# Criss-cross attention on eight cores: transposed lines set apart, two transfers moved forward and cut up, and the last four row groups written out

**Trace summary.** The page is one execution under the profiler, slowest core; times in us unless marked ns, Lnnn a source line. Parts: engine busy times, 40 slices in busy tenths (PEclk is TensorE's granted clock), DMA queues, the critical chain, the costliest instruction groups (busy, mean ns, idle before and its releaser), DMA issues.

```text
span 516.5 us, 10814 instructions; the slowest of 8 cores (514.2 to 516.5 us)
## 1 busy us (share of the span) xinstructions
PE 485.8 (94%) x3074; PEld 367.3 (71%) x3074; DVE 312.5 (60%) x621; ACT 195.2 (38%) x557; POOL 219.9 (43%) x268
## 2 busy tenths in 40 slices
PE   2999999999999999975999999999999999999996
PEld 1766666666666666634888878888888888887884
DVE  0255555444545555556767686767776777768672
ACT  0434343433334333462444244424442444234420
POOL 1222221222222222254744755475656665566560
PEclk9999999999999999996999999999999999999999
DMA  7999999999999998966465586557755775568222
GB/s 190 317 333 338 288 300 288 296 289 293 287 315 287 297 296 254 322 197 162 164 167 166 157 246 185 157 168 226 206 156 177 196 206 174 181 175 237 91 83 81
DMA packets 26767, 115.53 MB, mean 224 GB/s; under 512 B 3262, under 2 KB 3262, under 8 KB 16606
## 3 DMA queue, kind: packets, MB, share of 16 engines
q1 hardware_dynamic: 26710, 114.83, 74.1%
HBM read 81.20 MB, written 33.55 MB: 222 GB/s over the span
## 4 chain that ended last, share of the span: by engine, by line
PE 90%; ACT 3%; DVE 3%; issue 2%; DMA 2%; SPq 0%; ACTq 0%; DVEq 0%
PE ps_y L806 12%; PE ps_y L917 11%; PE ps_y L919 11%; PE ps_y L918 11%; PE ps_z L865 11%; PE ps_t L907 6%; PE ps_y L799 6%; PE ps_t L873 6%; PE ps_p L851 3%; PE ps_z L890 3%; PE ps_z L892 3%; PE ps_z L891 3%; PE ps_e L835 2%; PE ps_e L830 2%; DMA tiles<-x_rows 2%
## 5 line engine op out<-in xcount | busy, mean ns | idle before, releaser
L431 POOL TENSOR_TENSOR x_lo<-tiles,x_hi 128x512 fp32r<-128x512 f32 x64 | 82.6, 1294 | 105.4 <-ACT x_hi L518 105.3
L425 POOL COPY qk_own<-qk_row 64x128 f32<-64x128 f32 x128 | 51.5, 402 | 172.4 <-DVE qk_row L594 159.6
L917 PE MATMUL ps_y<-wv_hi,t_hi 128*128 128x512 f32 x256 | 105.9, 414 | 0.0
L919 PE MATMUL ps_y<-wv_hi,t_lo 128*128 128x512 f32 x256 | 100.4, 392 | 0.0
L918 PE MATMUL ps_y<-wv_lo,t_hi 128*128 128x512 f32 x256 | 99.8, 390 | 0.0
L525 ACT ACTIVATE t_hi<-ps_t 128x512 fp32r<-128x512 f32 x64 | 38.1, 595 | 148.8 <-PE ps_t L907 148.7
L671 DVE COPY x_turned<-ps_t 128x512 f32<-128x512 f32 x40 | 27.7, 691 | 107.8 <-PE ps_t L873 107.8
L437 POOL TENSOR_TENSOR xb<-tiles,gbv 128x512 f32<-128x512 f32 x64 | 82.6, 1292 | 1.2 <-DVE ost L706 1.2
L706 DVE SCALAR_TENSOR_TENSOR ost<-ps_y,scale,xb 128x512 f32<-128x512 f32 x64 | 48.0, 750 | 45.0 <-PE ps_y L919 43.7
L806 PE MATMUL ps_y<-tiles,wqk 128*128 128x256 f32 x256 | 65.6, 400 | 0.0
L676 DVE TENSOR_TENSOR t_lo<-ps_t,t_hi 128x512 fp32r<-128x512 f32 x64 | 44.1, 689 | 26.8 <-ACT t_hi L525 26.6
(11 more groups left out here) (65 smaller groups left out, 712.0 us busy)
## 6 DMA issues: line engine op xcount, KB each, us to landing
tiles<-x_rows SPq DMA_DIRECT2D x31, 1024.0 KB, 10.3
row_sums<-ost SPq DMA_DIRECT2D x64, 256.0 KB, 8.0
tiles<-x_cols SPq DMA_DIRECT2D x16, 1024.0 KB, 9.4
tiles<-row_sums SPq DMA_DIRECT2D x15, 1024.0 KB, 8.3
out<-ost SPq DMA_DIRECT2D x15, 1024.0 KB, 6.1
x_lines_in<-x_lines SPq DMA_DIRECT2D x16, 512.0 KB, 9.2
x_lines_in<-x_lines SPq DMA_DIRECT2D x16, 256.0 KB, 8.8
tiles<-x_rows SPq DMA_DIRECT2D x4, 256.0 KB, 8.0
```

Of the source, the lines that this page charges most:

```text
L425: nc.gpsimd.tensor_copy(own[half_rows(odd), g.n * PAIRS + pair], new[half_rows(pair), odd]).then_inc(own_ok, 1)
L431: nc.gpsimd.tensor_tensor(x_lo[:, r, :], x_col(c, r), f32(x_hi[:, r, :]), ALU.subtract).then_inc(xcl_ok, 1)
L917: nc.tensor.matmul(bank, t_hi[:, r, l], wv_hi[:, ck, :], start=ck == 0, stop=False)
L919: last = nc.tensor.matmul(bank, t_lo[:, r, l], wv_hi[:, ck, :], start=False, stop=ck == CK - 1)
```

**Timings so far.**

- median of three runs: 517.36 us
- the profiled execution, its own time: 518.06 us
- its span on the slowest core: 516.5 us
- PE busy: 485.8 us (94%)
- DVE, ACT, POOL busy: 312.5, 195.2, 219.9 us
- DMA read and written: 81.20 MB and 33.55 MB
- chain that ended last, PE's share: 90%

**Task.**

```python
q = jnp.einsum('oc,bchw->bohw', Wq, x) + bq[None, :, None, None]
k = jnp.einsum('oc,bchw->bohw', Wk, x) + bk[None, :, None, None]
v = jnp.einsum('oc,bchw->bohw', Wv, x) + bv[None, :, None, None]
energy_H = jnp.einsum('bchw,bciw->bhwi', q, k)
energy_H = jnp.where(diag, -jnp.inf, energy_H)
energy_W = jnp.einsum('bchw,bchj->bhwj', q, k)
attn = jax.nn.softmax(jnp.concatenate([energy_H, energy_W], axis=-1), axis=-1)
out = jnp.einsum('bciw,bhwi->bchw', v, attn_H) + jnp.einsum('bchj,bhwj->bchw', v, attn_W)
return gamma[0] * out + x
```

**Patch.**

- In a pass of the row loop the two or three transposed lines of a group no longer stand together: one comes between the two projections, one behind them, and the third behind the transposed exponentials.
- Wv (1 MB) was loaded whole in pass 25 and split in passes 28 and 29. It is now loaded in four pieces in passes 5 to 8, and split in passes 10 to 13. The first column tile (1 MB) goes in four pieces into the buffer that Wv has left, in passes 14 to 17, and is split in passes 19 to 22. The other column tiles keep their ring, and tiles 2 and 3 are requested after the last row group.
- The biases of q and k and gamma come with the weights of q and k in one transfer, and the bias of v comes already repeated over 128 partitions.
- The last four row groups are written out by hand. The column energies of group 0 and the transposed row statistics now come before the row sums of groups 30 and 31, the energies of column group 1 after the first two column sums, and VectorE copies the last row pair of q and k in GpSimd's place.

```diff
-WV_AT = NR - 7
-COLS_AT = NR - 6
-WV_SPLIT = NR - 4
+WV_AT = 5
+WV_SPLIT = 10
+FIRST_COLS_AT = 14
+FIRST_SPLIT = 19
+COLS_AT = NR - 4
...
+                if WV_AT <= g < WV_AT + CK:
+                    part = slice((g - WV_AT) * C, (g - WV_AT + 1) * C)
+                    sp.dma_start(xb[:, g - WV_AT, :], w_v[:, part]).then_inc(wv_in, 16)
+                if g == WV_AT + CK:
+                    sp.dma_start(gbv[:, :], b_v).then_inc(b_in, 16)
+                if FIRST_COLS_AT <= g < FIRST_COLS_AT + LINES:
+
+                    sp.wait_ge(wv_split, CK)
+                    part = slice((g - FIRST_COLS_AT) * C, (g - FIRST_COLS_AT + 1) * C)
+                    sp.dma_start(xb[:, g - FIRST_COLS_AT, :], x_cols[0, :, part]).then_inc(first_in, 16)
+                if g == COLS_AT:
+                    load_cols(group(NR + 1))
                 if row(g + L_RING):
                     load_lines(row(g + L_RING))
-                if g == NR - LATE:
-                    load_early_sums(c0)
-                if g >= NR - LATE:
-                    late_sums(row(g))
                 store_sums(row(g))
-
+            late_sums(row(NR - 2))
+            load_early_sums(c0)
+            late_sums(row(NR - 1))
+            store_sums(row(NR - 2))
+            store_sums(row(NR - 1))
+            load_cols(group(NR + 2))
+            load_cols(group(NR + 3))
...
+                if g == WV_SPLIT + 1:
+                    own_kept(g)
+                    wv_low(0)
+                    wv_low(1)
+                if g == WV_SPLIT + 2:
+                    own_kept(g)
+                    wv_low(2)
+                    wv_low(3)
+                if g == FIRST_SPLIT + 1:
+                    own_kept(g)
+                    xc_low(c0, 0)
+                    xc_low(c0, 1)
+                if g == FIRST_SPLIT + 2:
+                    own_kept(g)
+                    xc_low(c0, 2)
+                    xc_low(c0, 3)
+                if g == FIRST_SPLIT + 3:
+                    own_kept(g)
+                    pool.wait_ge(gbv_ok, 1)
+                    pool.wait_ge(xcl_ok, LINES)
+                    for r in range(LINES):
+                        add_bias(c0, r)
...
+                if FIRST_SPLIT <= g < FIRST_SPLIT + 2:
+                    xc_high(c0, 2 * (g - FIRST_SPLIT))
+                    xc_high(c0, 2 * (g - FIRST_SPLIT) + 1)
+            keep_lower(row(NR - 2))
+            exps(row(NR - 3))
+            pt_high(row(NR - 3))
+            exps(row(NR - 2))
+            turn_even(row(NR - 1), 0, 1)
+            keep_lower(row(NR - 1))
+            pt_high(row(NR - 2))
+            turn_even(row(NR - 1), 1)
+            exps(row(NR - 1))
+            keep_row_sums()
+            pt_high(row(NR - 1))
+            exps(c0)
+            row_factor(c0)
+            pt_high(c0)
...
+            c0 = group(NR)
+            for g in range(-3, NR - 4):
+                now, keep, weigh, turn = row(g), row(g + 2), row(g + 1), row(g + 3)
                 if weigh:
                     top_energy(weigh)
-                if g == NR - 1:
...
+                turn_odd(turn)
+                if g == WV_SPLIT + 2:
                     scale_bias()
-                if g == NR - 1:
-                    pt_low(weigh)
-            c0 = group(NR)
+            top_energy(row(NR - 3))
+            keep_upper(row(NR - 2))
+            keep_sums(row(NR - 4), 0)
+            keep_sums(row(NR - 4), 1)
+            top_energy(row(NR - 2))
+            keep_upper(row(NR - 1))
+
+            dve.wait_ge(upper_kept, 3 * NR)
+            dve.wait_ge(lower_kept, 2 * NR)
+            for odd in range(2):
+                nc.vector.tensor_copy(own_lines()[half_rows(odd), NR * PAIRS - 1],
+                                      new_of(row(NR - 1))[half_rows(1), odd]).then_inc(last_own_ok, 1)
+            turn_odd(row(NR - 1))
+            top_energy(row(NR - 1))
+            keep_sums(row(NR - 3), 0)
+            keep_sums(row(NR - 3), 1)
+            top_energy(c0)
+            keep_row_tops()
+
+            dve.wait_ge(stat_top_ok, 2)
+            joint_top(c0)
+            row_below(c0)
+            keep_sums(row(NR - 2), 0)
+            keep_sums(row(NR - 2), 1)
+            keep_sums(row(NR - 1), 0)
+            keep_sums(row(NR - 1), 1)
+            pt_low(c0)
+
+            dve.wait_ge(stat_sum_ok, 2)
             row_total(c0)
             both_totals(c0)
             inverse(c0)
             scales(c0)
-            top_energy(group(NR + 1))
             join(c0, 0)
             join(c0, 1)
             zt_low(c0, 0)
+            top_energy(group(NR + 1))
...
@@ -840,6 +936,9 @@
             def transpose_exps(g):
 
                 pe.wait_ge(exp_ok, g.u + 1)
+                if g.u == NR - 1:
+
+                    pe.wait_ge(masked_ok, 2)
                 if g.u <= NR:
 
                     wait(pe, pth_ok, g.u)
@@ -895,8 +994,9 @@
...
-            for g in range(-3, NR):
-                now, project, energy, weigh = row(g), row(g + 3), group(g + 2), group(g + 1)
+            def turn_x(g, first=0, past=LINES):
+                for r in g.turned_lines()[first:past]:
+                    transpose_x(g, r)
+
+            c0 = group(NR)
+            for g in range(-3, NR - 4):
+                now, project, energy, weigh = row(g), row(g + 3), row(g + 2), row(g + 1)
                 if now:
                     row_sums(now)
-                if project:
-                    project_other(project)
-                    project_own(project)
+                project_other(project)
+                turn_x(project, 0, 1)
+                project_own(project)
+                turn_x(project, 1, 2)
                 if weigh:
                     transpose_exps(weigh)
-                if project:
-                    for r in project.turned_lines():
-                        transpose_x(project, r)
+                turn_x(project, 2)
                 if energy:
                     energies(energy)
-                if g == NR - 2:
-                    transpose_stats()
-            c0 = group(NR)
+            row_sums(row(NR - 4))
+            transpose_exps(row(NR - 3))
+            project_other(row(NR - 1))
+            energies(row(NR - 2))
+            turn_x(row(NR - 1), 0, 1)
+            project_own(row(NR - 1))
+            transpose_exps(row(NR - 2))
+            turn_x(row(NR - 1), 1)
+            energies(row(NR - 1))
+            row_sums(row(NR - 3))
+            energies(c0)
+            transpose_stats()
+            row_sums(row(NR - 2))
+            transpose_exps(row(NR - 1))
+            row_sums(row(NR - 1))
+            transpose_exps(c0)
             column_sums(c0, 0)
             column_sums(c0, 1)
-
-            pe.wait_ge(stat_ok, 4)
+            energies(group(NR + 1))
+
+            pe.wait_ge(stat_top_ok, 2)
+            pe.wait_ge(stat_sum_ok, 2)
             transpose_joined(c0, 0)
...
-        "w_qk": np.concatenate([wq, wk]).reshape(P, CK, P).transpose(2, 1, 0).reshape(P, CK * P),
+        "w_qk": np.concatenate([np.concatenate([wq, wk]).reshape(P, CK, P).transpose(2, 1, 0).reshape(P, CK * P),
+                                np.concatenate([bq, bq])[:, None], np.concatenate([bk, bk])[:, None],
+                                np.full((P, 1), np.asarray(inputs["L0_conv_gamma"]).reshape(()))], 1),
         "w_v": wv.reshape(C, CK, P).transpose(2, 1, 0).reshape(P, CK * C),
-        "b_qk": np.stack([np.concatenate([bq, bq]), np.concatenate([bk, bk])], 1),
-        "b_v": bv.reshape(1, C),
-        "gamma": np.asarray(inputs["L0_conv_gamma"]).reshape(1, 1),
+        "b_v": np.tile(bv.reshape(1, C), (P, 1)),
```

More of the change, by code:

```diff
@@ L60 @@
 SMALL = 6
+SMALLS = 3
 def wait(engine, sem, count):
@@ L222, in criss_cross @@
         stat_mm = sem("stat_mm")
-        stat_ok = sem("stat_ok")
+        stat_top_ok = sem("stat_top_ok")
+        stat_sum_ok = sem("stat_sum_ok")
         small = sem("small")
@@ L243, in row_queries, with new_of, own_lines @@
             return qk_row[:, g.s, PAIRS * P:2 * PAIRS * P].rearrange("p (s n) -> p s n", s=2)
+        def new_of(g):
+            new = qk_row[:, g.s, :].rearrange("p (m n) -> p m n", n=P)[:, :, 0:WH]
+            return new.rearrange("p (k s) (w b) -> p b k s w", k=2, b=2)
+        def own_lines():
+            return qk_own[:, :, :].rearrange("p k (w s h) -> p h k s w", s=2, h=H // 2)
         def half_rows(half):
             return slice(half * CQ, (half + 1) * CQ)
+        wqk = wqk_all[:, 0:CK * P].rearrange("p (k n) -> p k n", n=P)
+        bqk = wqk_all[:, CK * P:CK * P + 2]
+        gam = wqk_all[:, CK * P + 2:CK * P + 3]
         def x_tile(g):
@@ L256, in x_col_slot @@
         def x_col_slot(c):
-            return S_RING + c.n % C_RING
+            return S_RING + (c.n - 1) % C_RING
         def x_col(c, r):
+            if c.n == 0:
+                return xb[:, r, :]
             return tiles[:, x_col_slot(c), r * C:(r + 1) * C]
@@ L362, in _ @@
             load_x(row(6))
-            for g in range(NR):
```

(78 more changed lines are left out.)

32 lines of the change are left out of this document (11 added, 21 removed).

**Predicted.** The prediction took the kernel to be bound by TensorE in both stages, with leaks in the row stage and the passage to columns. It summed 517.4 - 6 - 6.5 + 1 = 505.9 us and forecast 506, between 500 and 512.

**Effect.** The edit cost 4.0% of the run time.

The changed kernel takes 538.94 us, median of four runs (534.06 to 541.71), against 517.19 us before on the same chip: a ratio of 1.0402 (1.034 to 1.0464). It is slower by 4%, where a gain of 2% was forecast. The profiled execution took 534.06 us; its cores span 531.2 to 532.5 us, so that run is 16.0 us longer than before on its slowest core (516.5). In the other three runs the slowest cores took 536.1, 538.8 and 540.2 us at mean clocks of 0.986, 0.986 and 0.984.

A forecast was written before the change was run, and what follows sets the result against it.

The forecast's parts named there:

- The 6 us from setting the lines apart: Row stage: projections or exponentials fill the third transposed line's wait for a bank (8.1 us idle before transposes); 6 us gained.
- The 6.5 us from the passage: Passage from rows to columns: at most 11.7 us to be had, 5 us left for a remaining chain, 6.5 us gained.
- The largest gap before, 3.77 us: Passage, before column group 0's exponentials are transposed: sums of groups 30 and 31 and earlier statistics would go into it.
- its 5 us: Passage: 5 us left for the chain from maximum to projection and the last row sums' way through DMA.
- The 1 us for DMA: Row stage, passes 5 to 17: some 2.4 MB more take 7.5 us, mostly absorbed; 1 us charged.
- the lead of the x tiles: Row stage: x is requested seven groups ahead, which should absorb most of the 7.5 us of added transfers.
- The strongest rival of the prediction: Row stage limited by transfers: lines gain nothing, bytes cost about 8 us, passage wins 5; 520.5 us; slower overall 0.03.

**Why the prediction was wrong.**

The forecast was 506 us (500 to 512) with 0.93 on faster; the kernel took 538.94 us. Three of its steps failed: a stage that the sum left at nothing, and two gains that came out as losses.

**The main cause was outside the sum.** The prediction dealt with the row stage and the passage, and gave the column stage no term. It lost 11.6 of the 16.0 us by which the slowest core's span grew (516.5 to 532.5 us), and GpSimd's new order there is the cause of most of it: with that order put back, and with it only the times at which the column tiles are requested, the stage took 267.2 instead of 276.6 us, and the profiled span went from 532.5 to 526.9 us on its slowest core. Adding the bias one tile earlier made GpSimd's 1.3 us operations start when VectorE had written an output. VectorE's small operation for the joint maximum, which the exponentials wait for, then fell inside one of them: 1026 ns at the median instead of 164, and TensorE waited 14 times, 7.2 us in all. The Trainium skill, in "SBUF — State Buffer", section "SBUF: two separate sides", says that a VectorE operation with two inputs in SBUF and a GpSimd operation that reads SBUF exclude each other for their whole length. By that rule the profile agrees: the small operation ended at 306.40 us, GpSimd's at 306.37, and it was back at 164 ns with the old order. The same collision was there before the change, but on an operation for which no other engine waited: that one took 1258 ns at the median. So the edit moved a delay onto the critical path; it did not create one. It was part of the change, and the prediction gave it no price.

**A 12-byte widening cost too.** The biases and gamma behind the weights of q and k moved both parts of Wv from a multiple of 64 bytes to 32 bytes past one. The projection's median matmul took 396 ns instead of 389. With Wv, and what lies behind it, moved on to a multiple of 64 bytes it took 392 ns, and the stage 1.8 us less. The prediction had no term for this either.

**The 6 us from setting the lines apart came out as a loss of 4.2 us.** The prediction was right that this fills the wait for a free bank, which was 7.6 us in the row stage and went away. It did not ask what the lines had been filling. They stood between the transposed exponentials and the next energies, and covered the time in which ScalarE copies the former. With one line or none there, TensorE waited 28 times for that copy, 12.8 us, and two row groups took 13.7 to 13.8 us instead of 13.4 to 13.5. With the lines together again the 12.8 us were gone, 7.7 us of the old wait were back, and so was the old pace.

**The 6.5 us from the passage came out as a loss of 1.4 us.** The largest gap before, 3.77 us, was filled as forecast, and others opened. The sums of groups 30 and 31 now come later, and their way through DMA, for which the prediction had left room in its 5 us, became a wait of 5.8 us, longer than all of that room. Reading the early sums, 0.96 MB, between the two sets of small copies was about half of it: read first, the wait on one core was 2.7 instead of 5.2 us, and the passage of that core took 28.7 us, 4.6 less than in the changed kernel and 2.1 less than before. Three of the eight cores had so short a passage (28.7 to 29.3 us, against 30.8 to 31.3 before), the others not (30.2 to 32.5). So the rest of the new order can gain something, and one transfer in the wrong place hid it. A wait of 2.5 us for VectorE to empty a bank came behind its other copies, and one of 1.7 us for the low part of the transposed exponentials, which was to be filled, stayed. TensorE's clock was granted at 0.78 in the 15 us from 245 us on, behind the 5.8 us gap; at 0.66 between 230 and 245 us before.

**The 1 us for DMA was near the truth for the profiled run, by the wrong argument.** That run shows no wait of TensorE for a row-stage transfer once the stage is under way. The prediction spoke of the lead of the x tiles, seven groups. The transfers that come late are the loaded lines, requested only three groups ahead and behind the tiles in the same queue; their landing rose from 9.2 to 13.6 us. In the runs with a part of the change put back TensorE waited for them: on 13 of 24 cores, for 0.3 to 4.0 us, where the row stage kept the changed kernel's pace, and on all 16 cores, for 0.7 to 7.3 us, where it had its old pace again. With the first column tile's 1 MB left out none of eight cores waited, but none of the changed kernel's eight did in its profile either, so that this tile is the cause is likely and not shown. The strongest rival of the prediction, DMA as the true limit with a time of 520.5 us, was therefore right in part, though not in its reason: setting the lines apart did change the pace, and for the worse. With GpSimd's order, the place of Wv and the place of the transposed lines put back and the early sums read first, the kernel is still 1.0202 times as long as before (1.0164 to 1.0239), one core needs 514.7 us and another 526.7, and 6.6 us of that difference are waits for loaded lines.

What stays open: the profile accounts for 16.0 us, while the medians are 21.75 us apart. In the unprofiled runs the slowest cores were 4 to 8 us above the profiled 532.5 us, and how much of it is clock and how much a late transfer was not measured. Of the 9.4 us that GpSimd's order cost, 2.2 are not found among TensorE's waits. Nor is it known what keeps a projection matmul at 392 and not 389 ns with Wv at a multiple of 64 bytes; matmuls of the column sums, whose operands never moved, went from 389 to 397 ns as well.

**What to carry to other kernels.**

Price every hunk of a diff, also in the stage that the change is not about: one reordered line on an engine that is busy for 41% of the span cost 9.4 us, where the whole change was to gain 11.5. When work is moved out of a place to remove a wait, ask what it was hiding there. When two engines delay each other, look at which operation is hit and who waits for it, not only at whether it happens. When bytes are moved into a stage that already has its DMA share at 0.98, look also at the transfer with the shortest lead, and look at every core.

**What was not expected of the hardware.**

- A VectorE operation on 128x4 elements with two inputs in SBUF took 1.03 us while GpSimd worked on 128x512 in SBUF, and 0.16 us when it did not.
- With both parts of Wv moved by 32 bytes, from a multiple of 64 bytes (198784) to 32 past one (198816), a matmul of 512 columns took 396 instead of 389 ns at a granted clock of 1.00; moved on to 198848, in the kernel otherwise the same, it took 392 ns. The place is thus one reason, and not the only one.
- Of eight cores running the same program, one waited 7.3 us for loaded lines in the row stage and another 0.7 us, in the same execution.
